# Order of weight copies, value biases and two half shared chunks in a fused ViT block

## The chip, the cores and the metric

The kernel runs on one core of one Trainium2 chip. The metric is the device time in microseconds (us) of one execution; lower is better. Its engines are named as in the profile: PE is TensorE (PEld its weight loads), DVE is VectorE, ACT is ScalarE, POOL is GpSimd, SP is SyncE.

## The reference

64 images of 36 patches (2304 tokens, D = 256) go through one block of a vision transformer, all in float32:

```python
h = silu(patches @ W1 + b1) @ W2 + b2                  # 768 -> 256 -> 256
h = h + attention(layernorm(h))                        # 16 heads, masked within an image
xf = layernorm(h)
gates = top2(softmax(gelu(xf @ gw1 + gb1) @ gw2 + gb2))   # 8 experts, 2 per token
out = mlp(xf, Ws1, bs1, Ws2, bs2)                      # shared expert, 256 -> 512 -> 256
for e in range(8):
    out = out + gates[:, e:e+1] * mlp(xf, We1[e], be1[e], We2[e], be2[e])
h = h + out
```

## The kernel before, in words

Every engine has an instruction order written out by hand; semaphores join them. No scheduler or planner is at work.

**Attention stage.** Tokens are held in 18 tiles of 128; attention runs in 22 groups (steps 0 to 21) of 108 tokens, three images each. In step s PE makes the scores of group s (`scores`, L752), transposes the probabilities of group s-1, multiplies them by the values, and takes in the output projection of one tile (`project`, L802) and, in some steps, the value projection of one or two tiles (`tile_values`, L739). From step 15 on (`step_late`, L910) quarters of the router's hidden units fill in. `VALUES_AT` gives the steps with values; of the late ones these are 16 (tiles 15 and 16) and 18 (tile 17). DVE in each step (`step_a`, L1472): masked scores, row maximum, normalisation of an earlier tile (`dve_norm2`, L1435), row sums (`dve_sums`), then in late steps the residual (`dve_residual`, L1425: one addition and two statistics) and after it the value biases (`dve_values`, L1460). POOL turns the statistics into a reciprocal root (`pool_rstd2`, L1906). The scores of the next step wait for both `v_ready` and `x1_done`, the value biases and the residual's addition. SP copies biased values to their place in between (`move_values`).

**Routing.** Router logits, top-2 choice and rank of each token go through PE, ACT and DVE chunk by chunk (9 chunks of 256 tokens). POOL scatters each tile's rows twice to lists by expert (L1978, 36 scatters). DVE computes a table of 40 tiles (36 of one expert each, and 4 mixed ones of two experts with 64 rows each). In the meantime PE works at the shared expert: `shared_hidden(j, half)` (L982) is 8 passes of hidden units for chunk j, ACT applies the gelu (`act_shared`), `shared_out(j)` (L1002) is the output product, 16 passes, and DVE adds it to the residual (`dve_shared`, L1632). Up to the first expert tile the hidden units of chunks 0 to 4 and the outputs of chunks 0 to 2 are made.

**Expert tiles.** SP loads a tile's rows, PE transposes them (`rows_t`, L1073), `up`, ACT's gelu, `down`; DVE copies the expert's first weights (L1764), adds the output bias (`dve_ey`, L1777), and POOL scatters the result to memory (`put_rows`, L1986). All is run two tiles deep by `pipeline`. A mixed tile has its hidden units computed with the rows as the stationary side (`up_mixed`, L1107), copied by ACT (`act_mixed`, L1346), transposed back by PE (`turn_mixed`, L1119), summed with their biases by DVE (`dve_mixed`, L1802), put through the gelu by ACT (L1353), and multiplied (`down_mixed`, L1126). For the second of its experts DVE copies the down weights (`dve_down_w`, L1786). DVE's order in a step is, for tiles g, g-1, g-2: up weights of g (`dve_up_w_mixed`), token numbers and column biases of g-1 (`dve_meta_mixed`, L1793), output bias of g-2 (L1812), down weights of g-1, mixed sum of g-1.

```python
def dve_down_w(G):
    e = expert_in(G, 1)
    dve.wait_ge(S["ey_done"], G.g - 1)
```

In the last tile's step one half chunk, `shared_hidden(5, 0)`, stands on PE in front of the last second product.

**Tail.** PE makes `shared_hidden(5, 1)`, `shared_out(4)`, and then hidden units and outputs of chunks 6 to 8 and the outputs left (the loop behind `pipeline` in the tensor block). `shared_out(j)` waits for DVE's addition of chunk j-2, so the last, of chunk 8, waits for `acc_ready` 7. When the last tile's scatter has landed, SP loads all results back (18 loads, L635), DVE combines them (`combine`, L1849, 4 operations a chunk, L1854 and L1859) with the additions of shared chunks in between in a fixed order: 4 after the second combination, 5 after the sixth, 6, 7 and 8 at the end. SP stores each chunk of the output when it is ready.

Of the kernel before, what the change touches and what calls it, by code (L numbers as in the profile page):

```python
# [26 lines left out]
P = 128  # L27
IMAGES, SEQ = 64, 36
D = 256
# [5 lines left out]
CH = HID // P  # L35
# [38 lines left out]
EARLY = 4  # L74
# [4 lines left out]
CK = TT // 2  # L79
# [141 lines left out]
def is_mixed(G):  # L221
    return isinstance(G.g, int) and G.g >= FULL
# [11 lines left out]
def out_bank(j):  # L234

    return 6 if j == EARLY - 1 else 5 - j % 2
# [55 lines left out]
def vit_kernel(nc, a):  # L292
    ctx = ExitStack()
    with ctx:
# [21 lines left out]
        ws2 = sb("ws2", [P, CH, D])  # L316
# [141 lines left out]
        at = sb("at", [1, LIST, E])  # L458
# [195 lines left out]
        def _(pe):  # L654
# [327 lines left out]
            def shared_hidden(j, half):  # L982
                if half == 0:
                    if j == 0:
                        pe.wait_ge(S["ws1_in"], 16)
                        pe.wait_ge(S["gelu_done"], CK - 1)
                    if j == 1:
                        pe.wait_ge(S["gelu_done"], CK)
                    wait(pe, S["shgelu_done"], j - 1)
                last = hidden(j, ws1, half, bank[half_bank(2 * (CK + j) + half)])  # L990
                if half == 1:
                    last.then_inc(S["sh_done"], 1)
# [9 lines left out]
            def shared_out(j):  # L1002
                if j == 0:
                    pe.wait_ge(S["ws2_in"], 16)
                    pe.wait_ge(S["xn2t_ready"], TT)
                if j == 1:
                    pe.wait_ge(S["logit_out"], CK)
                if j == EARLY - 1:
                    pe.wait_ge(S["be1_ready"], 1)
                    pe.wait_ge(S["table_steps"], 1)  # L1010
                pe.wait_ge(S["shgelu_done"], j + 1)
                wait(pe, S["acc_ready"], j - 1)
                for i in range(2):
                    for c in range(CH):
                        b = out_bank(j) if j < CK - 1 else 5 - i
                        last = mm(bank[b][:, i * D:(i + 1) * D], gh[1 - j % 2][:, c, i * P:(i + 1) * P],  # L1016
                                  ws2[:, c, :], start=c == 0, stop=c == CH - 1)
                    if j == CK - 1 and i == 0:
                        last.then_inc(S["so_half"], 1)
                        pe.wait_ge(S["acc_ready"], j)  # L1020
                last.then_inc(S["so_done"], 1)

            def route_small(i):

# [48 lines left out]
            def rows_t(G):  # L1073
                u4 = G.r
                wait(pe, S["xet_ready"], G.g - 1)
                if G.is_number(0):
                    pe.wait_ge(S["acc_ready"], EARLY - 1)
                if G.is_number(1):
                    pe.wait_ge(S["acc_ready"], EARLY - 2)
                pe.wait_ge(S[f"xe{u4}_in"], 16 * rows_loaded(G))  # L1080
                for c in range(CD):
                    last = nc.tensor.transpose(bank[5 - G.par][:, c * P:(c + 1) * P], xe[u4][:, c * P:(c + 1) * P],  # L1082
                                               ident[:, :])
                last.then_inc(S["xet_done"], 1)
# [53 lines left out]
            def step_d(at):  # L1138
                if at(1).exists:
                    if is_mixed(at(1)):  # L1140
                        up_mixed(at(1))
                    else:
                        up(at(1))
                if at(0).exists and not at(0).is_number(0) and not at(0).is_number(1):
                    rows_t(at(0))
                if at(2).exists:
                    if at(2).is_number(TILES - 1):
                        shared_hidden(EARLY + 1, 0)
                    if is_mixed(at(2)):
                        down_mixed(at(2))  # L1150
                    else:
                        down(at(2))
                if at(1).exists and is_mixed(at(1)):
                    turn_mixed(at(1))

            rows_t(Group(4, 0, 0, TILES))
            shared_out(EARLY - 1)
            rows_t(Group(4, 0, 1, TILES))
# [6 lines left out]
            for i in range(EARLY, CK):  # L1165
                if i + 1 < CK:
                    for half in range(i == EARLY, 2):
                        shared_hidden(i + 1, half)
                shared_out(i)


        @block.scalar
# [201 lines left out]
        def _(dve):  # L1374
            V = nc.vector

            def dve_pre(j, m):

                dve.wait_ge(S["emb_done"], 2 * j + m + 1)
                wait(dve, S["silu_done"], j - 1)  # L1380
                V.tensor_scalar(pre[j % 2][:, m, :], embed_bank(j, m)[:, m * CHUNK:(m + 1) * CHUNK], b1c[:, m:m + 1], None,
                                ALU.add).then_inc(S["pre_done"], 1)
# [77 lines left out]
            def dve_values(ts):  # L1460
                dve.wait_ge(S["v_done"], (0, *VALUES_AT).index(values_step(ts[0])) + 1)
                for t in ts:
                    if t >= V_ROWS:

                        g = ((t - V_ROWS + 1) * P - 1) // NG
                        dve.wait_ge(S[f"v{(g - 1) % 2}_in"], 16 * v_moved(g - 1))
                        dve.wait_ge(S[f"v{g % 2}_in"], 16 * v_moved(g))
                    at = t % 2 * D
                    V.tensor_tensor(v_heads[t % V_ROWS], bank[1][:, at:at + D].rearrange("p (u s d) -> p s u d", s=2, d=DH),
                                    vbr.rearrange("p (u s d) -> p s u d", s=2, d=DH), ALU.add).then_inc(S["v_ready"], 1)  # L1470

            def step_a(s):  # L1472
                first, _, last = EMBED_AT.get(s, NONE)
                if s in TOKEN_IN and s > 1:
                    dve_token(TOKEN_IN[s])
                masked(s)
                if s == 1:
                    largest(s)
                    dve_token(TOKEN_IN[s])
                if s in TOKEN_IN:  # L1480
                    dve_norm1(TOKEN_IN[s])
                if s > 1:
                    largest(s)
                if ends(first):
                    dve_pre(*first[0:2])
                if s - 1 in PROJECT_IN:
                    dve_norm2(PROJECT_IN[s - 1])
                if s in SILU_AT:
                    dve_silu(SILU_AT[s])
                dve_sums(s)  # L1490
                if ends(last):
                    dve_pre(*last[0:2])
                if s in PROJECT_IN and s >= LATE:
                    dve_residual(PROJECT_IN[s])
                if s in VALUES_AT:
                    dve_values(VALUES_AT[s])
                if s % 2 and s // 2 + 1 < PAIRS:
                    dve_queries(s // 2 + 1)
                if s in PROJECT_IN and s < LATE:
                    dve_residual(PROJECT_IN[s])  # L1500
                if s == PLACES_AT:
                    places()
                if s == PLACES_AT + 1:
                    places_empty()
                if s == PLACES_AT + 2:
                    places_added()
# [286 lines left out]
            def dve_meta_mixed(G):  # L1793
                dve.wait_ge(S[f"xe{G.r}_in"], 16 * rows_loaded(G))
                dve.wait_ge(S[f"away{G.r}"], (G.use(4) - 1) * 16)
                for h in range(2):
                    e = expert_in(G, h)
                    V.tensor_copy(mixed_b[:, G.g - FULL, :, h], be1c[:, ds(e * CH, CH)]).then_inc(S["mixed_bias"], 1)
                    last = V.tensor_copy(etok[G.r][half_of(h), :], xe[G.r][half_of(h), ds(e + D, 1)])
                last.then_inc(S["meta_done"], 1)  # L1800
# [20 lines left out]
            def step_d(at):  # L1821
                if at(0).exists and not at(0).is_number(0) and not at(0).is_number(1):
                    if is_mixed(at(0)):
                        dve_up_w_mixed(at(0))
                    else:
                        dve_up_w(at(0))
                if at(1).exists:
                    if is_mixed(at(1)):
                        dve_meta_mixed(at(1))
                    else:  # L1830
                        dve_meta(at(1))
                if at(2).exists:
                    if is_mixed(at(2)):
                        dve_ey_mixed(at(2))
                    else:
                        dve_ey(at(2))
                if at(1).exists and is_mixed(at(1)):
                    dve_down_w(at(1))
                    dve_mixed(at(1))

            dve.wait_ge(S["tabled"], 1)
# [224 lines left out]
```

## Time and profile before

| | |
|---|---|
| median of 3 runs | 475.94 us (475.31 to 476.63) |
| the profiled execution's own time | 476.1 us |
| its span in the trace | 474.2 us |
| PE / DVE / POOL / ACT busy | 461.1 / 251.8 / 202.4 / 179.6 us |
| bytes moved by DMA | 50.35 MB, mean 106 GB/s |

The span is the profiled part of one execution; 1.9 us of its time lie around it. Times in rows count from the span's start. The fp32 product shows as two passes, so a product over 128 rows is two entries of an "x" count. The number in brackets at a row's end is the time for which the engine stood idle before it, and the instruction or transfer that ended the idle time; "issue" means that the profile shows none. Ends of PE's instructions are modelled, and successive ones overlap a little.

### The profile page before, as it was taken

The numbers are of one execution on the slowest core, as the hardware profiler recorded it, in microseconds if no ns is written. First come the engines' busy times: TensorE is split into PE (matmuls) and PEld (weight loads), VectorE is DVE, ScalarE is ACT, GpSimd is POOL, SyncE is SP. The second block draws the span as 40 slices with busy tenths as digits, with TensorE's granted clock in tenths as the row PEclk, the third lists the DMA queues.
The fourth block names the chain that finished last, engine by engine and source line by source line (L and its number), as shares of the span: only waits on it lengthen the run. The fifth ranks groups of instructions, "written<-read, shape, count | busy, mean of one in ns | idle before, by whom it ended". The sixth has DMA issues, their size and how long they took to land.

```text
span 474.2 us, 13455 instructions
## 1 busy us (share of the span) xinstructions
PE 461.1 (97%) x4525; PEld 393.7 (83%) x4526; DVE 251.8 (53%) x710; ACT 179.6 (38%) x466; POOL 202.4 (43%) x274
## 2 busy tenths in 40 slices
PE   8999999999999999999999989999999999998997
PEld 6988888888888888787677879999999999954786
DVE  1567775766668665564456833333333333345294
ACT  1213433343343344457544423443344433332121
POOL 3233666655666554655677711222333223312100
PEclk9999999999999999999999999999999999999999
DMA  8904322332232242103922431222222222210394
GB/s 261 324 16 100 100 76 53 85 113 84 62 113 77 66 116 78 29 26 148 373 107 104 173 103 58 69 79 68 67 67 68 80 77 67 67 47 24 105 345 171
DMA packets 43872, 50.35 MB, mean 106 GB/s; under 512 B 13200, under 2 KB 38960, under 8 KB 43568
## 3 DMA queue, kind: packets, MB, share of 16 engines
q1 hardware_dynamic: 38384, 38.80, 27.0%
q0 software_dynamic: 3648, 10.11, 6.2%
q10 hardware_dynamic: 1792, 0.79, 0.6%
q8 instruction: 31, 0.51, 0.4%
q14 instruction: 17, 0.14, 0.1%
HBM read 31.28 MB, written 13.68 MB: 95 GB/s over the span
## 4 chain that ended last, share of the span: by engine, by line
PE 90%; DVE 3%; issue 3%; SPq 2%; DMA 1%; ACT 1%; POOL 0%; DVEq 0%
PE low L1092 14%; PE high L1103 13%; PE bank L667 8%; PE low L816 8%; PE high L723 7%; PE low L769 6%; PE bank L1016 4%; PE high L780 4%; PE low L747 3%; PE low L809 3%; PE bank L697 3%; PE bank L816 3%; PE low L797 2%; PE bank L1082 2%; PE high L1134 2%
## 5 line engine op out<-in xcount | busy, mean ns | idle before, releaser
L1986 POOL DMA_INDIRECT away<-routed,etok x40 | 45.5, 1137 | 124.7 <-DVE routed L1777 106.8
L1092 PEld LDWEIGHTS low<-routed,arena 128*128 128x128 f32 x576 | 69.7, 192 | 1.8
L1092 PE MATMUL low<-routed,arena 128*128 128x128 f32 x576 | 69.9, 275 | 0.0
L1103 PE MATMUL high<-arena,routed 128*128 x288 | 68.1, 379 | 0.0
L1103 PEld LDWEIGHTS high<-arena,routed 128*128 128x128 f32 x288 | 51.9, 190 | 5.6
L1342 ACT ACTIVATE routed<-low,be1c 128x128 f32<-128x128 f32 x144 | 41.2, 368 | 16.9 <-issue 15.3
L1777 DVE TENSOR_TENSOR routed<-high,arena 128x256 f32<-128x256 f32 x36 | 15.3, 424 | 59.9 <-PE high L1103 59.9
L1191 ACT COPY arena<-high 72x432 f32<-72x432 f32 (+1 forms) x44 | 20.0, 505 | 70.9 <-PE high L780 70.9
L1915 POOL TENSOR_TENSOR arena<-arena,smax 108x576 f32<-108x576 f32 (+1 forms) x22 | 26.6, 1209 | 36.7 <-DVE smax L1408 36.6
L667 PE MATMUL bank<-arena,tokw 128*128 128x256 f32 x168 | 41.9, 382 | 0.1
L1978 POOL DMA_INDIRECT slots<-routed,slot_u x36 | 34.9, 969 | 13.4 <-issue 9.8
L1334 ACT COPY routed<-bank 128x256 f32<-128x256 f32 x40 | 14.9, 373 | 64.9 <-PE bank L1082 64.9
L1764 DVE COPY arena<-we 128x1024 f32 x36 | 25.0, 694 | 21.2 <-issue 20.0
L769 PEld LDWEIGHTS low<-arena 32*108 32x108 f32 (+1 forms) x1024 | 26.2, 168 | 9.1 <-issue 6.7
L816 PE MATMUL low<-x_all,ws 128*128 128x256 f32 x144 | 33.3, 381 | 0.0
L723 PE MATMUL high<-x_all,wattn 128*128 128x216 f32 (+1 forms) x176 | 33.1, 341 | 0.0
L667 PEld LDWEIGHTS bank<-arena,tokw 128*128 128x128 f32 x168 | 29.8, 190 | 3.2 <-issue 0.2
L1922 POOL TENSOR_TENSOR arena<-arena,rsum 108x576 f32<-108x576 f32 (+1 forms) x22 | 25.4, 1156 | 16.3 <-DVE rsum L1448 15.9
L1446 DVE TENSOR_REDUCE rsum<-arena 108x16 f32<-108x576 f32 (+1 forms) x22 | 16.5, 751 | 29.3 <-ACT arena L1183 29.3
L723 PEld LDWEIGHTS high<-x_all,wattn 128*128 128x128 f32 x176 | 30.7, 190 | 0.2
L769 PE MATMUL low<-arena 32*108 32x72 f32 (+1 forms) x1024 | 29.3, 257 | 1.5 <-issue 1.3
L816 PEld LDWEIGHTS low<-x_all,ws 128*128 128x128 f32 x144 | 26.9, 190 | 3.8 <-issue 0.4
(211 smaller groups left out, 817.6 us busy)
## 6 DMA issues: line engine op xcount, KB each, us to landing
routed<-slots SPq DMA_DIRECT2D x36, 132.0 KB, 2.1
we<-in_we SPq DMA_DIRECT2D x8, 512.0 KB, 3.9
arena<-in_we SPq DMA_DIRECT2D x1, 4096.0 KB, 13.3
v_two<-arena SPq DMA_DIRECT2D x96, 36.0 KB
we<-away SPq DMA_DIRECT2D x9, 256.0 KB, 5.6
arena<-away SPq DMA_DIRECT2D x9, 256.0 KB, 6.5
out_acc<-resid SPq DMA_DIRECT2D x8, 256.0 KB, 5.9
slots<-pad SPq DMA_DIRECT2D x8, 132.0 KB, 2.4
```

Of the source, the lines that this page charges most:

```text
L667: last = mm(embed_bank(j, m)[:, m * CHUNK:(m + 1) * CHUNK], w1[:, k, m * P:(m + 1) * P], patch[j % PATCHES][:, k, :], start=k == 0, stop=k ...
L723: last = mm(bank[b][:, c * WIDE:c * WIDE + n], w[:, k, c * P:(c + 1) * P], x_all[:, k, p * WIDE:p * WIDE + n], start=k == 0, stop=k == CD - 1)
L769: last = mm(low[0:n, b, c * 2 * SEQ:(c + 1) * 2 * SEQ].rearrange("p (s k) -> p s k", s=2), q_pad[quad, c, at:at + n], km[quad, c, :, own * ...
L816: last = mm(b[:, at:at + CHUNK], w[:, k, m * P:(m + 1) * P], x_all[:, k, j * CHUNK:(j + 1) * CHUNK], start=k == 0, stop=k == CD - 1)
L1092: last = mm(bank[2 + G.par][:, c * P:(c + 1) * P], up_w[G.par][:, k, c * P:(c + 1) * P], xe_t[G.par][:, k, :], start=k == 0, stop=k == CD - 1)
L1103: last = mm(bank[6 + G.par][:, 0:D], ehid_t[G.par][:, c, :], we2[:, ds(e * (CH * D) + c * D, D)], start=c == 0, stop=c == CH - 1)
L1342: last = nc.scalar.activation(ehid_t[G.par][:, c, :], bank[2 + G.par][:, c * P:(c + 1) * P], ACT.Gelu_apprx_tanh, bias=be1c[:, ds(e * CH + ...
L1764: V.tensor_copy(up_w[G.par].rearrange("p k n -> p (k n)"), we1[:, ds(e * (CD * HID), CD * HID)]).then_inc(S["upw_ready"], 1)
L1915: G_.tensor_tensor(p, p, spread_in(smax[0:n, :], [n, H, SEQ]), ALU.subtract).then_inc(S["diff_done"], 1)
L1922: G_.tensor_tensor(p, p, spread_in(rsum[0:n, :], [n, H, SEQ]), ALU.mult).then_inc(S["norm_done"], 1)
L1978: G_.indirect_dma_start(out=a["slots"], out_offset=bass.IndirectOffsetOnAxis(ap=slot_u[:, 2 * t + k:2 * t + k + 1], axis=0), in_=routed[:, ...
L1986: G_.indirect_dma_start(out=away, out_offset=bass.IndirectOffsetOnAxis(ap=etok[G.r][:, 0:1], axis=0), in_=eout[G.r][:, :], in_offset=None) ...
```

## The change

Four edits. On PE, `shared_hidden(EARLY + 1, 0)` (EARLY is 4) moves from the last tile's step to a place in front of the first `rows_t`. In its old place stands the first half of chunk 4's output (`shared_rows(EARLY, 0)`, split from `shared_out`), and the loop after the tiles makes only the second half of it. On DVE, `dve_values` comes before `dve_residual`, and a mixed tile's `dve_down_w` comes before its `dve_meta_mixed`.

```diff
@@ tensor block @@
                 for i in range(2):
-                    for c in range(CH):
-                        b = out_bank(j) if j < CK - 1 else 5 - i
-                        last = mm(bank[b][:, i * D:(i + 1) * D], gh[1 - j % 2][:, c, i * P:(i + 1) * P],
-                                  ws2[:, c, :], start=c == 0, stop=c == CH - 1)
-                    if j == CK - 1 and i == 0:
-                        last.then_inc(S["so_half"], 1)
-                        pe.wait_ge(S["acc_ready"], j)
-                last.then_inc(S["so_done"], 1)
+                    shared_rows(j, i)
+
+            def shared_rows(j, i):
+                for c in range(CH):
+                    b = out_bank(j) if j < CK - 1 else 5 - i
+                    last = mm(bank[b][:, i * D:(i + 1) * D], gh[1 - j % 2][:, c, i * P:(i + 1) * P],
+                              ws2[:, c, :], start=c == 0, stop=c == CH - 1)
+                if j == CK - 1 and i == 0:
+                    last.then_inc(S["so_half"], 1)
+                    pe.wait_ge(S["acc_ready"], j)
+                if i == 1:
+                    last.then_inc(S["so_done"], 1)
...
                     if at(2).is_number(TILES - 1):
-                        shared_hidden(EARLY + 1, 0)
+                        pe.wait_ge(S["acc_ready"], EARLY - 1)
+                        shared_rows(EARLY, 0)
...
+            shared_hidden(EARLY + 1, 0)
             rows_t(Group(4, 0, 0, TILES))
             shared_out(EARLY - 1)
             rows_t(Group(4, 0, 1, TILES))
...
-                shared_out(i)
+                if i == EARLY:
+                    shared_rows(i, 1)
+                else:
+                    shared_out(i)
@@ vector block @@
+                if s in VALUES_AT:
+                    dve_values(VALUES_AT[s])
                 if s in PROJECT_IN and s >= LATE:
                     dve_residual(PROJECT_IN[s])
-                if s in VALUES_AT:
-                    dve_values(VALUES_AT[s])
...
                     if is_mixed(at(1)):
+                        dve_down_w(at(1))
                         dve_meta_mixed(at(1))
...
                 if at(1).exists and is_mixed(at(1)):
-                    dve_down_w(at(1))
                     dve_mixed(at(1))
```

## Rows read from the trace of the kernel before

**Rows 1.** The page: TensorE's line of part 1 and its granted clock in 40 slices.

```profile
PE 461.1 (97%) x4525; PEld 393.7 (83%) x4526; DVE 251.8 (53%) x710; ACT 179.6 (38%) x466; POOL 202.4 (43%) x274
PEclk9999999999999999999999999999999999999999
```

**Rows 2.** Waits of PE: line, what ended them, us in total, times, longest.

```profile
PE high L1134 <- issue: 3.5, 4, 1.2
```

**Rows 3.** Timeline of steps 16 and 18: start, us, engine, line, operation, count, idle before.

```profile
175.28 1.99 PE L747 MATMUL low<-wattn,x_all 128*128 128x256 f32 x8
176.81 0.36 DVE L1429 TENSOR_TENSOR resid<-low,resid 128x256 f32<-128x256 f32 x1
177.78 0.76 DVE L1469 TENSOR_TENSOR arena<-low,rows 128x256 f32<-128x256 f32 x2
178.40 0.57 POOL L1900 TENSOR_TENSOR rstd<-rstd,expo 128x1 f32<-128x1 f32 x1
178.75 1.37 PE L769 MATMUL low<-arena 32*108 32x72 f32 x48 [0.38 <-issue]
181.64 0.40 DVE L1439 TENSOR_SCALAR xn<-resid,mv,rstd 128x256 f32<-128x256 f32 x1
...
193.09 1.10 PE L747 MATMUL low<-wattn,x_all 128*128 128x256 f32 x4
194.40 0.25 DVE L1448 RECIPROCAL rsum<-rsum 108x16 f32<-108x16 f32 x1
195.53 0.42 DVE L1469 TENSOR_TENSOR arena<-low,rows 128x256 f32<-128x256 f32 x1
196.17 1.37 PE L769 MATMUL low<-arena 32*108 32x72 f32 x48 [0.89 <-issue]
```

**Rows 4.** Timeline before the first expert tile, PE, ACT and POOL.

```profile
233.95 0.96 POOL L1978 DMA_INDIRECT slots<-routed,slot_u  x1 [2.02 <-DVE slot_u L1627]
...
271.53 1.57 ACT L1317 ACTIVATE arena<-low,cols 128x256 f32<-128x256 f32 x4 [2.10 <-PE low L816]
273.22 0.96 POOL L1978 DMA_INDIRECT slots<-routed,slot_u  x1 [0.30 <-issue]
274.79 3.62 PE L816 MATMUL low<-x_all,ws 128*128 128x256 f32 x16
280.03 0.41 PE L1082 MATMUL bank<-const,routed 128*128 128x128 f32 x2 [1.62 <-DMA routed<-slots]
```

**Rows 5.** Timeline of the mixed tiles: first output bias, tile 38's chain, tile 39's product.

```profile
420.70 0.42 DVE L1777 TENSOR_TENSOR routed<-high,arena 128x256 f32<-128x256 f32 x1 [1.15 <-PE high L1103]
...
431.43 0.86 DVE L1817 TENSOR_TENSOR routed<-high,arena 64x256 f32<-64x256 f32 x2 [1.62 <-PE high L1134]
432.35 0.76 DVE L1790 COPY pre<-arena 128x512 f32 x2
433.15 0.69 DVE L1807 TENSOR_TENSOR routed<-low,mixed_b 128x512 f32<-128x512 f32 x1
434.70 0.42 PE L1134 MATMUL high<-arena,routed 128*64 x1 [1.23 <-issue]
...
440.10 0.42 PE L1134 MATMUL high<-arena,routed 128*64 x1 [1.13 <-issue]
```

**Rows 6.** Timeline: a weight copy of VectorE and a scatter of GpSimd side by side.

```profile
417.44 0.96 POOL L1986 DMA_INDIRECT away<-routed,etok  x1 [2.69 <-DVE routed L1777]
417.49 0.69 DVE L1783 COPY arena<-we 128x1024 f32 x1 [0.34 <-issue]
```

**Rows 7.** Timeline of the tail, PE and DVE.

```profile
449.55 0.88 DVE L1854 SCALAR_TENSOR_TENSOR resid<-we,gate,resid 128x256 f32<-128x256 f32 x2 [6.47 <-DMA arena<-away]
464.52 7.07 PE L1016 MATMUL bank<-ws,arena 128*128 128x256 f32 x32
466.01 0.68 DVE L1641 TENSOR_TENSOR resid<-bank,resid 128x512 f32<-128x512 f32 x1
```

**Rows 8.** The chain that ended last, its last piece: start, us, what.

```profile
464.69 6.92 PE bank L1016 x32
```

## The prediction

> **What bounds the kernel now.** I read the page first: TensorE is busy for 97% of the span and VectorE for 53%, at a granted clock that never leaves its upper level [rows 1]. So a change that only reorders work can win two things: TensorE's pauses, and work standing behind the last point where another engine frees it. The waits of TensorE's queue come next, then the timeline around each. Four of the largest stand in front of the second products of the four mixed tiles, 3.5 us together [rows 2]. Two stand in front of the scores of steps 17 and 19, 0.38 and 0.89 us [rows 3]. One of 1.62 us stands in front of the first rows' transposes, until their load has landed [rows 4]. After the last tile TensorE runs shared chunks, the last 32 passes without a pause, and they end the chain [rows 7, 8].
>
> **Value biases before the residual (steps 16 and 18).** Only these two steps have both operations from step 15 on. The scores of the next step wait for the value biases and for the residual's addition. In step 16 VectorE runs the residual at 176.81 (0.36 us), its two statistics, then two biases at 177.78 (0.76 us the pair, ended 178.54); the scores start at 178.75, 0.21 us later [rows 3]. With the biases first they wait for the value product, 175.28 plus 1.99 is 177.27. The pair then issues until 177.99 and the residual ends at 178.37, so the scores could start at 178.58: 0.17 us earlier. In step 18 the product is long done (one tile, 193.09 plus 1.10) when the reciprocal ends at 194.65. The bias takes 194.57 to 194.99, the residual follows in its shadow until 195.30, the scores start at 195.51 instead of 196.17: 0.66 us. TensorE is free at 196.17 less 0.89, 195.28, so it can take that. What is late next is the statistic for the second normalisation: it ends 1.2 us later in step 16, about 179.05, GpSimd's two operations need 0.87 us up to the end of the power, and VectorE wants the result at 181.64 [rows 3]. So 1.5 us of cover remain; in step 18 more. Together **0.83 us**, at least 0 (if something else ends both waits) and at most their pauses, 1.27.
>
> **Half a chunk before the first rows' transposes.** It removes nothing; half a shared chunk of hidden units is 8 passes, at 6.92 us for 32 without a pause [rows 8], so 1.73 us. The product ahead begins at 274.79 and has 16 passes, 3.46 us, so TensorE is free at 278.25 and starts the transposes at 280.03 [rows 4]. The half would end at 279.98. Its bank was read last by the activation of chunk 3, which begins at 271.53 and ends near 273.1 [rows 4]; no wait. I take 0.1 us of cost for the fit: between 0 and, if the load should land as early as the queue is free, 1.73.
>
> Does the 0.83 us reach this place? The load waits for GpSimd's scatters, back to back from 233.95 to 273.22, 31 steps of 1.27 us, and that row began when VectorE had the second chunk's slots [rows 4], which hang on TensorE's rank products. Everything in front of it is released by TensorE or follows from it, so I let it move along.
>
> **Weight copies earlier (mixed tiles).** Today a mixed tile's VectorE order is: bias of the previous tile's output, two copies, mixed sum. For tile 38: output bias 431.43 (0.86 us), copies 432.35 (0.76), sum 433.15 (0.69), then ScalarE's activation, second product 434.70 with 1.23 us idle in front [rows 5]. The copies stand in the chain for 433.15 less 432.35, 0.80 us. Moved ahead, they run in VectorE's idle time before the output bias, 1.15 us at the first mixed tile and 1.62 us at tile 38; they need 0.76 plus 0.34 of register loads, 1.10. The product whose end they wait for is that of two tiles back, over by then. Nothing queued behind them (token numbers and column biases) is on TensorE's path, and the next tiles' loads ask for tokens of three tiles back. Hence:
> - tiles 38 and 39: the chain is 0.80 shorter and still just the longer one: 1.23 becomes 0.43 and 1.13 becomes 0.33. 1.6 us.
> - tiles 36 and 37: the other two pauses are 3.5 less 2.36, 1.14 us, each below 0.80. They vanish; and a pause is counted from a modelled end, which lies 0.16 us behind the point where a follower starts that waits for nothing (3.62 against 3.46 us for 16 passes [rows 4, 8]), so 1.14 to 1.46 us.
>
> Sum 2.7 to 3.1, taken **3.0 us**. If the chain had another member as long, the low end would be half, 1.5; the high end is all the pauses and the 0.3, 3.8.
>
> The copies also leave GpSimd's scatter of a finished tile alone. Today VectorE's copy of 0.69 us runs through GpSimd's descriptor work (both from about 417.45), and GpSimd takes 0.96 us there [rows 6]: neither shows a block. The Trainium skill, SBUF — State Buffer, section "SBUF: two separate sides", says that such a copy and a GpSimd instruction exclude one another for the whole instruction; this row does not bear it out for the copy. It would change only the rival below.
>
> **Half of chunk 4's output before the last tile's product.** It takes the place of the half chunk that covers this pause today, with the same 8 passes: nothing here. But behind the tiles one half chunk less is left, 1.73 us of TensorE. Does the end follow? VectorE's combining is set by the loads of the tiles' results, first used at 449.55, and runs on to the addition of chunk 6 at 466.01, 0.68 us, over at 466.69 [rows 7]. The last output chunk waits for that addition. Today TensorE arrives at 464.52 plus the 3.46 us of chunk 7's 16 passes, 467.98, after it. With 1.73 us less it arrives at 466.25 and waits until 466.69 plus 0.21, 466.90. So the tail gives 467.98 less 466.90, **1.08 us**; at worst 0, at best 1.73. VectorE becomes the bound of the tail. The start of this combining moves with the last tile, so the 3.0 us stay whole.
>
> **Sum.** 0.83 minus 0.1 plus 3.0 plus 1.08 is 4.8 us. Against the profiled execution (474.2 span, 476.1 in all) that is 471.3; its time is 0.16 above the median, and against the median of 475.94 it is **471.1 us**.
>
> **Rivals.**
> - *The early gain is lost before the first rows.* The scatters and pad stores end when they ended, and the half chunk's cover only grows: 471.1 plus 0.83, 471.9. For it: 31 fixed steps of GpSimd set the load. Against it: their first step waits for VectorE's slots.
> - *VectorE's tail is fuller than I think*, and the last chunk gains nothing from the half moved: 471.1 plus 1.08, 472.2. For it: VectorE has hardly a pause after 452. Against it: the additions and their distances are in the rows.
> - *The mixed tiles gain half*: a transfer, a register load or ScalarE's copy of the next tile's hidden units ends the waits next: 471.1 plus 1.5, 472.6.
> - *Little moves at all*: several of these at once, about 475.5.
> - *Slower.* The copies at their new place, in step with GpSimd's scatter of the tile before, wait for it: four tiles by up to 1.27 us (the 0.96 us of GpSimd plus its gap of 0.3 as between scatters) once the 1.15 us of idle time has no room left, each through output bias, sum and activation. That is 5.1 us against 4.8 gained, 476.2; it decides from 1.2 us per tile. Against it: the copy beside the scatter at 417.49 took 0.69 us like its fellows. The Trainium skill's rule named above is this one; by the figures of the same page, section "A bandwidth-pool intuition that's wrong", about 0.62 us for a descriptor DMA alone and 3.1 beside a copy, an estimate for four of them is up to 10 us.
>
> **How the numbers follow.** The measurement of this kernel tells about 0.3%, 1.43 us, from no change. Forecast 0.64; early gain lost 0.14; tail gains nothing 0.08; mixed tiles half 0.07; little moves 0.04; slower 0.03. The first four lie at or under 472.6, all below 474.5: faster 0.93. Within 0.3%: 0.05, the case of little and a third of the slower one. Slower: 0.02. The range goes from 470.1 (the pauses of steps 16 and 18 gone, 0.4, and a bit over half of the 0.8 between the mixed tiles' term and its high end, with no cost at the first rows, 0.1) to 472.4, which takes in the first two rivals.
>
> **What would show it.** Scores of steps 17 and 19 with 0.2 us of idle time each; the half chunk directly before the first transposes with no pause left there; VectorE's copies before token numbers and the sum right behind the output bias, pauses of about 0, 0, 0.4 and 0.3 before the four mixed products; in the tail a new pause of about 0.6 us before the last output chunk, ended by VectorE's addition of chunk 6. I am wrong if the mixed products keep pauses over 0.7 us, if the first transposes still wait over 0.5 us, or if the tail shrinks by the full 1.73 us or not at all.

## The result and the profile after

The changed kernel takes 472.86 us (median of 11 runs, 472.45 to 474.71) against 476.13 us of the kernel before beside it; the ratio is 0.9929, 95% interval 0.9914 to 0.9944. That is 3.3 to 3.4 us faster. The direction was forecast, the size was not: the prediction had 4.8 us, and its range ended at 472.4. The profiled execution has a span of 470.7 us against 474.2, 3.5 us less, and the rest of this section says where they lie.

The timelines of both traces can be cut at points that both have. Five of them are starts of TensorE rows, the last one is the start of VectorE's last addition (all in us):

| stretch | before | after | less | predicted |
|---|---|---|---|---|
| start to the value product of step 16 | 175.28 | 175.19 | 0.09 | 0 |
| to the scores of step 19 | 20.89 | 19.93 | 0.96 | 0.83 |
| to the first rows' transposes | 83.86 | 83.75 | 0.11 | -0.1 |
| to the transposes of tile 36 | 140.34 | 140.25 | 0.09 | 0 |
| to the first product after tile 39 | 21.60 | 20.33 | **1.27** | **3.0** |
| to VectorE's last addition | 29.66 | 28.62 | 1.04 | 1.08 |
| sum | 471.63 | 468.07 | 3.56 | 4.8 |

First the timeline of TensorE in the changed kernel, at the places of [rows 3] and [rows 4]: start, us, engine, line, operation, count, idle time before.

```profile
175.19 1.99 PE L747 MATMUL low<-wattn,x_all 128*128 128x256 f32 x8
178.46 1.37 PE L769 MATMUL low<-arena 32*108 32x72 f32 x48 [0.19 <-DVE resid L1438]
195.12 1.37 PE L769 MATMUL low<-arena 32*108 32x72 f32 x48
...
273.69 5.34 PE L816 MATMUL low<-x_all,ws 128*128 128x256 f32 x24
278.87 0.38 PE L1086 MATMUL bank<-const,routed 128*128 128x128 f32 x2
```

The scores of step 17 now wait 0.19 us, and for the residual's addition, as forecast. Those of step 19 don't wait at all. Before the first transposes 24 passes stand in one piece where 16 and a pause of 1.62 us stood, and no pause is left.

Now the waits of TensorE in the changed kernel (line, what ended them, us in total, times, longest). The line of the four mixed products, L1134 before, is L1138 here:

```profile
PE high L1138 <- DVE silu L1799: 1.3, 1, 1.3
PE high L1138 <- issue: 1.0, 2, 0.7
PE bank L1019 <- DVE resid L1650: 0.5, 1, 0.5
```

Where 3.5 us in four pauses stood [rows 2] (0.48, 0.62, 1.23 and 1.13 in the timeline), 2.2 us in three are left: 0.66 at tile 37, 1.28 at tile 38, 0.30 at tile 39. Tile 36 lost its pause and tile 39 most of it; tiles 37 and 38 gained nothing. The first line names a weight copy that ended just before, but tile 38's product starts 1.55 us behind the start of its mixed sum (431.45 and 433.00), as in the kernel before (433.15 and 434.70): it waits for the sum and ScalarE's activation, and they for the output bias ahead. The third line is the forecast new pause of the tail. What VectorE does in front of tile 36's and tile 37's output biases (L1826), in the timeline of the changed kernel:

```profile
421.47 0.43 DVE L1799 COPY tanh_h<-arena 128x512 f32 x1
421.81 0.42 DVE L1799 COPY silu<-arena 128x512 f32 x1
422.42 0.17 DVE L1807 COPY mixed_b<-be1c 128x4 f32 x1 [0.19 <-issue]
422.54 0.15 DVE L1808 CAST etok<-routed 64x1 uint32 x1
423.28 0.17 DVE L1807 COPY mixed_b<-be1c 128x4 f32 x1 [0.59 <-issue]
423.48 0.15 DVE L1808 CAST etok<-routed 64x1 uint32 x1
424.88 0.86 DVE L1826 TENSOR_TENSOR routed<-high,arena 64x256 f32<-64x256 f32 x2 [1.25 <-issue]
...
430.56 0.86 DVE L1826 TENSOR_TENSOR routed<-high,arena 64x256 f32<-64x256 f32 x2 [1.25 <-issue]
```

The copies stand ahead of the token numbers, as the edit wants. But the bias at 424.88 starts 1.25 us behind the last token number and its idle time ends with "issue", not with the product. The product was over: the next transposes on TensorE begin at 423.77. The chain that ended last, followed in the same place, shows what VectorE's sequencer (DVEq) did in that time (start, us, what):

```profile
423.43 0.20 DVEq L1768
423.63 0.14 issue
423.77 0.19 DVEq L1768
423.96 0.03 issue
424.00 0.02 DVEq L1768
424.02 0.03 issue
424.05 0.30 DVEq L1768
424.35 0.03 issue
424.38 0.19 DVEq L1768
424.57 0.03 issue
424.61 0.02 DVEq L1768
```

L1768 is `expert_in`: it loads an expert's number from the table into a register. The pieces repeat: a load (0.30), register arithmetic (0.19), a check (0.02), with gaps 0.62 us from one number to the next. A mixed tile has six of them in VectorE's queue: one for the up weights, one for the down weights, two for the column biases, two for the output bias. All the loads and their arithmetic, in the view of that line:

```profile
L1768 DVEq TENSOR_LOAD <-table x24: 298/302/349, 411.9 to 436.2; - x24
L1768 DVEq FUSED_REGOPS  x24: 190/190/190, 412.3 to 436.5; - x24
```

The Trainium skill, DMA: Bandwidth & Descriptors, section "Latency and other measured facts", gives about 600 ns as the floor of a `tensor_load`. Here the load itself has a median of 302 ns, below that floor, and the measurement decides; one number with its arithmetic and check costs the queue 0.62 us.

One number was dearer. In front of tile 38's second column bias (428.96, 1.02 us idle) the same chain has 0.41 us of "issue" between the arithmetic and the check, from 428.38 to 428.80, and it leads on to the bias at 430.56. So 0.41 us of tile 38's pause come from there; its cause is open.

The kernel before had these loads too. Its views of that line (L1759 there) between 429.7 and 431.5 us, and TensorE's next transposes:

```profile
L1759 DVEq TENSOR_LOAD <-table x2: 298/298/299, 429.6 to 430.6; - x2
L1759 DVEq SEQ_ASSERT  x2: 23/23/23, 430.5 to 431.2; - x2
430.95 0.66 PE L1122 MATMUL low<-const,routed 128*128 128x128 f32 x4
```

The output bias at 431.43 [rows 5] starts 0.2 us behind the last check and 0.48 us behind the transposes that follow the product on TensorE; at the two mixed biases around it (425.81 and 436.82) the latter distance is 0.25 and 0.24. So the two loads (1.0 us from one to the next here, the dearer kind again) filled the 1.62 us of idle time and even held that bias back a little, though its row names the product. I had read all of it as room.

At the end of the changed kernel, TensorE and VectorE in the timeline, to be read beside [rows 7]:

```profile
446.95 0.88 DVE L1863 SCALAR_TENSOR_TENSOR resid<-we,gate,resid 128x256 f32<-128x256 f32 x2 [6.40 <-DMA arena<-away]
...
460.27 3.62 PE L1019 MATMUL bank<-ws,arena 128*128 128x256 f32 x16
463.51 1.28 DVE L1650 TENSOR_TENSOR resid<-bank,resid 128x512 f32<-128x512 f32 x2
464.34 3.69 PE L1019 MATMUL bank<-ws,arena 128*128 128x256 f32 x16 [0.46 <-DVE resid L1650]
468.07 0.42 DVE L1646 TENSOR_TENSOR resid<-bank,resid 128x256 f32<-128x256 f32 x1 [1.23 <-PE bank L1019]
```

Combining begins 2.60 us earlier than before, chunk 6's addition 2.50 us earlier. The last output chunk is held back by it and starts at 464.34 instead of 467.98, 3.64 us earlier.

### The profile page after: what moved, and what is told of

Its sections match the earlier page's. It is cut to its first block, busy times and chain, and to the rows that moved or that the text cites. A ratio compares the mean times of both kernels' runs of the same rounds, so it can differ in the third digit from the quotient of the medians.

```text
span 470.7 us, 13454 instructions
## 1 busy us (share of the span) xinstructions
PE 461.1 (98%) x4525; PEld 393.5 (84%) x4526; DVE 251.9 (54%) x710; ACT 179.5 (38%) x466; POOL 202.1 (43%) x274
## 4 chain that ended last, share of the span: by engine, by line
PE 85%; DVE 6%; issue 3%; DVEq 2%; DMA 2%; ACT 1%; SPq 1%; POOL 1%; POOLq 0%
PE low L1096 14%; PE high L1107 13%; PE bank L667 8%; PE low L816 7%; PE high L723 7%; PE low L769 6%; PE high L780 4%; PE low L747 3%; PE low L809 3%; PE bank L697 3%; PE bank L1019 3%; PE low L797 2%; PE bank L816 2%; PE bank L1086 2%; DVEq L1768 1%
```

## The experiments

The theory after the result: **a mixed tile's expert numbers fill VectorE's sequencer in front of the output bias**, so the copies, moved there, push the bias out behind its product, at tiles 37 and 38. Rivals: the copies' own time, or a port they share with GpSimd, keeps VectorE; or another part of the change disturbed the mixed tiles. Ten more kernels ran, each against the kernel before on the same chip; the ratio is the comparison to go by, as the median of the kernel before was between 476.11 and 476.53 us beside them. The column "mixed" is the stretch of the table above, from tile 36's transposes to the first product behind tile 39, "tail" the one behind it, both in us and from each kernel's one trace.

| kernel | median us | ratio to before, interval | mixed | tail |
|---|---|---|---|---|
| before | 476.13 | | 21.60 | 29.66 |
| changed | 472.86 | 0.9929, 0.9914 to 0.9944 | 20.33 | 28.62 |
| copies_back | 475.15 | 0.9977, 0.9968 to 0.9986 | 21.61 | 29.07 |
| only_copies | 474.80 | 0.9976, 0.9964 to 0.9987 | 20.33 | 29.66 |
| keep_regs | 471.88 | 0.9908, 0.9892 to 0.9923 | 18.48 | 28.95 |
| more_loads | 477.00 | 1.0013, 1.0004 to 1.0022 | 23.87 | 29.28 |
| only_values | 475.46 | 0.9992, 0.9976 to 1.0008 | 21.60 | 29.66 |
| only_halves | 475.76 | 0.9991, 0.9982 to 1.0001 | 21.60 | 29.38 |
| before_keep | 475.50 | 0.9990, 0.9981 to 0.9999 | 20.89 | 29.65 |
| keep_tail | 470.54 | 0.9888, 0.9874 to 0.9902 | 18.47 | 27.93 |
| tail_first | 472.25 | 0.9916, 0.9902 to 0.9929 | 20.34 | 27.94 |
| values_back | 474.10 | 0.9951, 0.9938 to 0.9965 | 20.31 | 29.19 |

**copies_back** and **only_copies**: the copies' move taken out of the change, and alone.

```diff
                 if at(1).exists and is_mixed(at(1)):
+                    dve_down_w(at(1))
                     dve_mixed(at(1))
```

> The changed kernel with the weight copies of the mixed tiles back behind the output bias; the rest of the change stays. Theory (register loads fill VectorE's queue in front of the output bias, so the move gave only 1.3 us in the mixed tiles): 1.3 us slower than the changed kernel, about 474.3, with pauses before the four mixed products as in the kernel before, 3.5 us together. Rival (the move is worth the 3.0 us predicted and something else lost 1.7): 3.0 us slower, about 475.9.

> The kernel before with the weight copies alone moved. Theory: 1.3 us faster than before, about 474.9, the output bias of tiles 36 and 37 again ending its idle time with 'issue' about 1.25 us behind the last token number. Rival (the moved half chunk or the values disturbed the mixed tiles): 3.0 us faster, about 473.1.

The mixed stretch is 21.61 us without the move and 20.33 with it, whatever the rest of the kernel does: the move is worth 1.27 us and the other parts don't touch it. The rival that another part disturbed the tiles is out. The median of only_copies is the one expected (474.80 for 474.9), and its biases of tiles 36 and 37 end idle times of 1.26 and 1.24 us with "issue". The median of copies_back, 475.15, lies between the 474.3 expected and the 475.9 of the rival and decides nothing; in its trace 0.45 us more stand in a longer tail, of which below, and 0.53 before the first transposes.

**keep_regs**: the numbers are loaded once per tile and expert and stay in registers, 2 instead of 6.

```diff
+            kept = {}
+
             def expert_in(G, h):
-                return dve.value_load(table[...], min_val=0, max_val=E - 1)
+                if (G.g, h) not in kept:
+                    kept[G.g, h] = dve.value_load(table[...], min_val=0, max_val=E - 1)
+                return kept[G.g, h]
```

> The changed kernel where VectorE loads each mixed tile's two expert numbers once and keeps them in registers, 2 loads a tile instead of 6. Nothing else changes. Theory: the output bias starts about 0.2 us behind its product at every mixed tile and the pauses before the four products become 0, 0, 0.4 and 0.3: 1.2 to 1.7 us faster than the changed kernel, about 471.3. Rival (the copies' own time or a port is what keeps VectorE): within 0.3 us of the changed kernel, with the bias as late as now.

Timeline of this kernel, VectorE's output biases (L1831) and TensorE's mixed products:

```profile
424.86 0.86 DVE L1831 TENSOR_TENSOR routed<-high,arena 64x256 f32<-64x256 f32 x2 [1.75 <-PE high L1138]
429.56 0.86 DVE L1831 TENSOR_TENSOR routed<-high,arena 64x256 f32<-64x256 f32 x2 [1.46 <-PE high L1138]
432.01 0.42 PE L1138 MATMUL high<-arena,routed 128*64 x1 [0.17 <-DVE silu L1804]
436.57 0.42 PE L1138 MATMUL high<-arena,routed 128*64 x1 [0.30 <-issue]
```

The biases are released by the products again, and the pauses are 0, 0, 0.17 and 0.30. The mixed stretch is 18.48 us, 1.85 less than in the changed kernel and 3.12 less than before. The copies still stand at their new place, so neither their own time nor a port keeps VectorE; those rivals fall. Its median is 1.0 us under the changed kernel's, a little less than the 1.2 to 1.7 expected and less than the 1.85 us of the stretch. In the traces, whose spans differ by 0.7 us, the tail takes back 0.33, and 0.58 stand ahead of step 16's value product (175.77 against 175.19), a point that lies between 175.11 and 175.83 in the twelve traces, whatever the edit. The intervals of the two ratios overlap a little.

**more_loads**: two unused loads more in front of each mixed output bias.

```diff
             def dve_ey_mixed(G):
-                e = [expert_in(G, h) for h in range(2)]
+                e = [expert_in(G, h) for h in (0, 1, 0, 1)][2:]
```

> The changed kernel with two more loads of the same expert numbers in front of each mixed tile's output bias, their values unused. Theory: a load costs VectorE's queue about 0.5 us, so the biases of tiles 36, 37 and 38 come 1.0 us later each and the last one's is hidden behind its product: 2.5 to 3.0 us slower than the changed kernel, about 475.7. Rival (loads run ahead in the shadow of other work): no more than 0.3 us slower.

```profile
426.50 0.86 DVE L1826 TENSOR_TENSOR routed<-high,arena 64x256 f32<-64x256 f32 x2 [2.48 <-issue]
...
439.07 0.86 DVE L1826 TENSOR_TENSOR routed<-high,arena 64x256 f32<-64x256 f32 x2 [2.49 <-issue]
```

These are tiles 36 and 38 in its timeline. The idle time is 2.48 us, four numbers of 0.62; the mixed stretch grows by 3.54 us, against six added numbers in front of three biases at 0.62, 3.7. I had 0.5 us per number, 2.5 to 3.0 us and 475.7. The kernel as a whole is a little slower than the one before (477.00): eight register loads take back 3.54 us of the 3.56 that the change gained in the traces, and its tail is 0.66 us longer than the changed kernel's.

One thing more differs here. Behind the pause of 1.90 us before tile 37's product TensorE's granted clock fell to its lower level, 1.2 of 2.4 GHz: 0.82 of full speed from 428 to 430 us, 0.50 from 430 to 432, 0.83 from 432 to 434. That product took 3.33 us up to the next transposes instead of 1.88. It isn't what makes the stretch longer: the output bias behind it starts 2.45 us after the last token number, no later than the loads alone put it elsewhere (2.48 and 2.49), and the pause before tile 38's product shrinks to 0.80. The four executions at a mean clock of 1.000 took 476.53 to 477.17 us, the seven at 0.996 took 476.10 to 477.75.

**before_keep**: the registers kept, in the order of before.

> The kernel before with the two expert numbers of a mixed tile kept in registers and all else as it was. Theory: in the old order most loads lie behind the products, so only the 0.34 us in front of tile 36's copies and tile 38's lag go: 0.4 to 0.7 us faster, 475.5. Rival (loads cost the same wherever they stand, as they did in the changed order, 1.8 us): 474.3.

The stretch shrinks by 0.71 us only (21.60 to 20.89), against 1.85 in the changed order: in the old order most numbers load while VectorE waits for a product. Which price a load has depends on what it stands in front of. The rival (the same cost anywhere) falls, by the stretch and by the median of 475.50. Read the other way, moving the copies is worth 1.27 us with six loads a tile and 2.41 us with two (20.89 to 18.48).

**only_values** and **values_back**: the value biases' order alone, and taken out.

> The kernel before with the value biases alone in front of the residual. Theory: 0.96 us less from step 16's value product to the scores of step 19, kept up to the first rows' transposes, 475.1. Rival (the slot load does not move along, GpSimd's fixed scatter steps hold it): the 0.96 turn into a longer pause before the first transposes and the time stays at 476.1.

> The changed kernel with the value biases back behind the residual. Theory (the parts add up): 0.96 us slower than the changed kernel, 473.8, the scores of steps 17 and 19 waiting 0.38 and 0.89 us again. Rival (the value order brought nothing once the half chunk stands before the first transposes, because the slot load sets their start): the same 472.9, with no pause before the transposes in the changed kernel but one of 0.9 us here gone.

In only_values the stretch from the value product of step 16 (175.80) to the scores of step 19 (195.72) is 19.92 us, 0.97 less, and the one to the first transposes 83.71, with a pause of 1.52 us there against 1.62. The gain arrives: the slot load moves along, the rival is out. The ratio, 0.9992, can't be told from 1, as its interval reaches from 0.9976 to 1.0008. Taken out of the changed kernel the values cost 1.2 us by the medians (474.10) where 0.96 was expected, and the pauses of 0.39 and 0.89 us are back. In its trace the stretch to the scores of step 19 is 0.95 us longer than in the changed kernel (20.88), the one to the first transposes 0.21 (83.96), so the gain isn't taken back there, and the tail 0.57.

**only_halves**: the two half chunks alone.

> The kernel before with the two half chunks alone moved. Theory: the half chunk fills the pause before the first transposes, the mixed tiles keep all four pauses, and the tail is 0.7 to 1.1 us shorter, bound by VectorE's addition of chunk 6 and so by the loads of the tiles' results: 475.1 to 475.4. Rival (TensorE bounds the tail): 1.73 us shorter, 474.4, with no pause before the last output chunk.

Its tail is 29.38 us, only 0.28 less than before, with a pause of 1.22 us before the last output chunk. It agrees with neither number in full: VectorE is the bound, as the theory has it, but the gain is below the 0.7 expected, the median of 475.76 above the 475.4, and the ratio can't be told from 1. The reason is in its timeline, in VectorE's second combination (L1863) and the last output chunk:

```profile
452.77 0.88 DVE L1863 SCALAR_TENSOR_TENSOR resid<-we,gate,resid 128x256 f32<-128x256 f32 x2 [1.48 <-DMA arena<-away]
467.72 3.69 PE L1019 MATMUL bank<-ws,arena 128*128 128x256 f32 x16 [1.22 <-DVE resid L1650]
```

VectorE waited 1.48 us for the second load of results. In the traces of this study that wait is between 0.47 and 1.48 us. Where TensorE sets the end it is hidden: the four traces without the moved half have waits of 0.67 to 0.92 and a tail of 29.65 or 29.66. Where VectorE does it is paid: waits of 0.78, 1.05, 1.16, 1.20, 1.43 and 1.48 go with tails of 28.62, 28.95, 29.07, 29.19, 29.28 and 29.38. So the term of 1.08 us is right for a wait like that of the kernel before and smaller for a longer one. Why the load comes later in some traces I did not find out.

**tail_first** and **keep_tail**: chunk 6's shared addition directly behind its combination, in the changed kernel and in keep_regs.

```diff
             combine(6)
+            add_shared(6, 7)
             combine(7)
             combine(8)
-            add_shared(6, 7)
             add_shared(7, 8)
```

> The changed kernel with one thing moved: chunk 6's shared addition directly behind its own combination. Theory: the pause of 0.46 us before the last output chunk goes and the tail gets the full 1.73 us of the half chunk moved, 0.6 to 0.7 us faster than the changed kernel, 472.2. Rival (what the reorder gained beside the kept registers came from elsewhere): the same 472.9.

> The changed kernel with the numbers kept in registers and, in the tail, chunk 6's shared addition directly behind its own combination, ahead of those of chunks 7 and 8. Theory (VectorE's addition of chunk 6 holds the last output chunk back by 0.5 to 0.8 us): the pause before the last output chunk goes, 0.5 to 0.9 us faster than with the registers alone, about 471.1. Rival (the end is set by the loads of the results anyway): the same 471.9.

In both the pause before the last output chunk is gone. TensorE in keep_tail's timeline:

```profile
458.64 7.07 PE L1019 MATMUL bank<-ws,arena 128*128 128x256 f32 x32
```

The last 32 passes run in one piece again, and the tail is 27.93 and 27.94 us: 1.73 and 1.72 less than before, the whole half chunk. The expectation of tail_first held (472.25 for 472.2); keep_tail, at 470.54, was better by 0.6 than the 471.1 expected. Each one's interval still overlaps that of the kernel it builds on, so the 0.68 and 1.02 us rest on the tails of the traces. keep_tail is the best version here: 0.9888 of the time before (0.9874 to 0.9902), 5.3 us.

## Why the prediction was right or wrong

- **Value biases**: right. 0.96 us for 0.83. The residual ends the wait of step 17, as worked out, and in step 19 a little more came, since TensorE wasn't held at all: the 0.2 us of idle time named as a sign came for step 17 only. The statistics had their cover: the normalisation of step 17 starts on time, and no new wait is in the list.
- **It reaches the first rows**: right; the trace of only_values shows it without the half chunk, its median alone doesn't.
- **Half chunk before the transposes**: right. The pause is filled; of the traces with the edit two show a rest, of 0.32 us in copies_back and 0.27 in tail_first. The 0.1 us of cost can't be judged: the stretch is 83.71 to 84.21 us in the four traces without the edit and 83.75 to 84.28 in the eight with it.
- **Weight copies**: the step that failed. The prediction said that the copies "run in VectorE's idle time before the output bias, 1.15 us at the first mixed tile and 1.62 us at tile 38; they need 0.76 plus 0.34 of register loads". The direction and the place were right, the size was not: 1.27 us for 3.0. The low end of that term, 1.5, was missed too. The idle time was not idle for the sequencer: 1.25 us of it at a mixed output bias were the loads of two expert numbers, which leaves next to no room for copies of 1.10 us in the 1.29 us before tile 36's bias (425.81) and none in the 1.62 before tile 37's (431.43). And a number costs 0.62 us, not 0.34; the 0.34 is what a row shows as a pause when the rest of the load lies in the shadow of the instruction ahead. Tile 36 had room because the bias in its way belongs to a tile of one expert, which loads one number; tile 39, by the order of the queue, because no up weights remain to be copied. At tiles 37 and 38 the copies pushed the bias of the tile ahead out, and the pauses stayed at 0.66 and 1.28 us. With two loads a tile instead of six the move is worth 2.41 us. The 3.12 us of keep_regs against the kernel before come near the predicted 3.0 by luck: 0.71 of them are what fewer loads bring without the move.
- **The half of chunk 4's output and the tail**: right, 1.04 us for 1.08, with VectorE's addition of chunk 6 as the new bound. That the size fits to 0.04 us is partly luck. The condition that I missed is that from then on the loads of the results count: the changed kernel's trace had a wait of 0.78 us there, near the 0.67 of the kernel before, and five other kernels with the same move, with waits of 1.05 to 1.48, got 0.28 to 0.71 us.
- **Rivals**: "the mixed tiles gain half" (472.6, with "a register load" among its causes) is the one that came; it had a chance of 0.07 and lay outside the range. The chance was too low for a term whose cover was read from one view. The slower rival did not come: the output biases are late by the loads, and a copy beside GpSimd's scatter keeps its time (0.69 us at 416.25 in the changed kernel, beside a scatter of 0.96 from 416.19). Over the traces the scatter's instruction took between 0.95 and 1.27 us, which no run explains. The rule of the Trainium skill named there (SBUF — State Buffer, section "SBUF: two separate sides"), a full block, is not seen at work.

The pauses left can't be told from the median's noise one by one (the intervals reach about 0.15%, 0.7 us, to either side); the stretches of the traces repeat within 0.03 us in the mixed tiles and are what the readings rest on.

## What to carry to other kernels

Idle time of an engine in a profile is idle time of its arithmetic: before moving work into it, look at what its sequencer does there (register loads, address arithmetic), which is not counted as busy and can hide behind the name of a wait's releaser. Load a value that several instructions need once and keep it in a register; each load stands in the engine's queue in front of the next instruction. And where a change hands the bound of a stage to another engine, the order of that engine's last operations is worth a look: here the next 0.68 us of the tail were one moved line away.

## What the runs showed that I had not expected

A number from a table in on-chip memory costs VectorE's queue 0.62 us each time it is loaded, with its arithmetic: idle times of 1.25 us before a mixed bias with two numbers and 2.48 us with four. And the second load of the tiles' results lands with a scatter of 1 us from trace to trace (VectorE waits 0.47 to 1.48 us for it). There is one trace of each kernel, so it is not shown whether kernels or executions differ; in the kernel before it would not show in the time, because TensorE was the later one.
